# The last two pairs of experts are added by products with ones and zeros, and two pieces of the routing change places

## The chip, the cores and the metric

One core of one Trainium2 chip runs the whole program: TensorE (PE), VectorE (DVE), ScalarE (ACT), GpSimd (POOL) and SyncE (SP, which issues most of the DMA transfers). The metric is the device time of one execution in microseconds, as the median over runs. The kernel before takes 1580.5 us (three runs, 1580.43 to 1587.26).

## The reference

Two blocks work on 2048 tokens of width 512 (4 batches of 512). Every part adds to the residual x:

```
x = x + attention0(layernorm(x), ctx)     # 16 heads, 64 context rows, folded weights
x = x + feedforward0(layernorm(x))        # 2048 hidden, squared relu, layernorm at the end
x = x + attention1(layernorm(x), ctx)     # 16 heads of 32, causal mask
x = x + experts(layernorm(x))             # 64 experts, top 4, at most 64 tokens an expert, and a shared expert
```

The part that matters here is the last one:

```
logits = xn @ w_router.T;  top 4 of 64 experts for each token;  w = softmax(top values)
each expert takes its first 64 tokens, in token order
y[e, slot] = (silu(x_e @ w_gate[e]) * (x_e @ w_up[e])) @ w_down[e] * w[e, slot]
out = x + scatter_add(y to the tokens) + shared expert (silu(xn @ sg) * (xn @ su)) @ sd
```

## The kernel before

The program is one list of units of work, made by `main_plan` (L362 on); every engine walks the same list and takes from each unit the instructions that are its own. So the order of the list is the order of each engine's queue, and semaphores join the engines. The units that the change touches are these.

In attention 1 with routing, `step(g)` runs for g = -3 to 31 (L402). Its units are the scores `s` of step g + 3, the turning of the probabilities `p` of step g + 1 (TensorE transposes into a bank, ScalarE takes the high half, VectorE the low half, L1667), the softmax, in some steps a turned batch `x`, then in steps 9, 11, 17, 19, 25 and 27 the pair `r_exp` and `rc`, then the values `v` of step g (twelve products, from the halves that the previous step made) and the folded values `w`. `rc` is the rank count: five small products (L1179 to L1182) that count, for each token of 256, how many earlier tokens chose the same expert. They wait for GpSimd's mask (L983). VectorE reads them in `rank` (L1582). Turned things share two PSUM banks `tb` in turn: a unit's bank is free when the unit two turns before has been copied out (`own_bank`). At the end of a step `routing` appends `rx` (turn the normalized rows of a tile, L1156) and `rl` (the logits of two tiles, L1168). Behind step 31 the plan writes out the end of the last batch by hand.

In the expert stage 32 pairs q of experts run one after another: `e_gate` and `e_up` (L1237), a unit of the shared expert, `ht` (turn the hidden rows; VectorE copies them out, L1773), `xg` (turn the rows gathered for the next pair) and `ey` (the products with w_down, L1258). ScalarE scales the 128 rows of the pair by their weights (L1503), and GpSimd adds them with an indirect DMA to `sums_d` in device memory (L935), one scatter behind another. `sums_d` holds two tables, one for each half of a pair; the first begins with x. SP keeps seven expert weight slots filled: it loads the next experts when a pair is done with its slot (L891 to L900).

When all 32 scatters have landed, the tail runs (L902 to L907 on SP, L1774 to L1782 on VectorE, L1504 to L1508 on ScalarE): eight groups of 256 tokens, each loaded in two transfers of 512 KB, three groups in flight; VectorE adds the two tables, then the shared expert's rows `r_xt`, 128x1024 each time, and ScalarE's queue stores 512 KB.

Of the kernel before, what the change touches and what calls it, by code (L numbers as in the profile page):

```python
# [17 lines left out]
F32 = mybir.dt.float32  # L18
F32R = mybir.dt.float32r
# [295 lines left out]
PARTS = 3  # L315
# [37 lines left out]
def main_plan():  # L353
# [40 lines left out]
    def step(g):  # L394
# [86 lines left out]
    for b in range(NB):  # L481
        for i in range(IT):
# [3 lines left out]
             ("r_scale", LAST, 3), ("rx", LAST, 3), ("rl", LAST, 0), ("unit", 1), ("r_exp", LAST, 0), ("rc", LAST, 0),  # L486
# [3 lines left out]
    for q in range(QS):  # L490
# [4 lines left out]
        plan += [("ht", q)] + ([("xg", q + 1)] if q + 1 < QS else []) + [("ey", q)]  # L495
# [4 lines left out]
def main_block(nc, d, semaphores, ident, row_consts, base, a_hi, a_lo, kbd_hi, kbd_lo, z_mom, z_xl, z_ld, z_xn,  # L500
# [108 lines left out]
    parts = at("o_parts", 16, [P, PARTS, 2, 2, D])  # L609
    total = at("o_total", 64, [P, PARTS, 2, D])  # L610

# [40 lines left out]
    with ExitStack() as ctx:  # L652
# [16 lines left out]
        (s0_full, mx0_done, s0_free, exp0_done, sum0_done, rc0_done, p0_done, pv0_done, res0_done) = semaphores(  # L669
            *("z_" + n for n in ("s_full", "mx_done", "s_free", "exp_done", "sum_done", "rc_done", "p_done",  # L670
                                 "pv_done", "res_done")))
# [17 lines left out]
         y_full, y_done, scattered, held, added) = semaphores(*("e_" + n for n in (  # L689
             "sh_ld", "unit_full", "unit_act", "unit_dve", "xg_full", "xg_copied", "g_full", "u_full", "sg_done",  # L690
             "h_done", "ht_full", "ht_copied", "y_full", "y_done", "scattered", "held", "added")))
# [3 lines left out]
        part_ld = semaphores(*(f"o_part_ld{i}" for i in range(PARTS)))  # L695
        v20_ld = part_ld[0:2]
        out_stored = semaphores(*(f"o_stored{i}" for i in range(PARTS)))
# [31 lines left out]
        def group(dram, n, first_row):  # L729
            return dram[first_row + n * 2 * P:first_row + (n + 1) * 2 * P, :].rearrange("(g p) d -> p g d", p=P)  # L730

# [4 lines left out]
        def _(sp):  # L736
# [25 lines left out]
            for u in plan:  # L762
# [10 lines left out]
                elif kind == "v0" and u[2] % ST == ST - 1 and u[1] + 1 < NB:  # L773
                    sp.wait_ge(pv0_done, u[1] * M + u[2] + 1)
                    load_v20(u[1] + 1, u[2] // ST)
                elif kind == "res0":
                    b, st = u[1], u[2] - ST
                    n = b * ST + st
                    sp.wait_ge(res0_done, n + 1)
# [86 lines left out]
                elif kind == "s" and u[1:] == (LAST - 1, M - 1):  # L866
                    sp.wait_ge(s_full, LAST * M)
# [5 lines left out]
                elif kind == "v" and u[1:] == (LAST, ST - 1):  # L873
                    sp.wait_ge(pv_done, LAST * M + ST)
# [4 lines left out]
                elif kind == "s" and u[1:] == (LAST, M - 1):  # L879
                    sp.wait_ge(s_full, STEPS)  # L880
# [5 lines left out]
                elif kind == "v" and u[1:] == (LAST, M - 1):  # L886
                    sp.wait_ge(pv_done, STEPS)
# [4 lines left out]
                elif kind == "e_up":  # L892
# [944 lines left out]
```

## Time and profile before

| | |
|---|---|
| median of 3 runs | 1580.5 us |
| the profiled execution | 1583.23 us, span 1581.4 us |
| PE busy | 1450.5 us (92%) |
| DVE, ACT, POOL busy | 683.5, 369.6, 374.6 us |
| mean granted TensorE clock | 0.958 of full speed |
| DMA traffic | 292 MB, mean 185 GB/s |

Busy time is an average over stages: the experts run from about 1136 to 1538 us, and from there to 1581 there is no instruction of TensorE. A row of the timeline gives start, duration, engine, line and operation, and in brackets how long the engine had been idle and what released it.

### The profile page before, as it was taken

To read this page: it belongs to the slowest core of one execution; us is meant where nothing else is said; L and a number is where in the kernel's file an instruction comes from. 1 tells how busy PE (TensorE), PEld (TensorE's weight loads), DVE (VectorE), ACT (ScalarE), POOL (GpSimd) and SP (SyncE) were. 2 spreads that over 40 slices of the span, in tenths; PEclk is the share of its full clock that TensorE was granted. 3 is DMA by queue.
4 is the path that set the end of the run, shared out by engine and by line. 5 is a ranking of instruction groups with operands and counts; after the bars stand their busy time and mean duration, and the time that the engine had idled before them with its cause. 6 is when DMAs were issued, how large, how long until landed. Compare 5 with 4: busy or idle time off the path is not lost.

```text
span 1581.4 us, 18212 instructions
## 1 busy us (share of the span) xinstructions
PE 1450.5 (92%) x7000; PEld 1018.1 (64%) x7000; DVE 683.5 (43%) x1298; ACT 369.6 (23%) x659; POOL 374.6 (24%) x412
## 2 busy tenths in 40 slices
PE   6879999999999999999979989898999999999980
PEld 4548888888888888887756667676444444444430
DVE  4436666574435215235347877675311111111114
ACT  3323222223332212222323323232111111111110
POOL 1001111121215215225313332332222222222210
PEclk9879999998999989999999999999999999999995
DMA  8976345544321001001113311236499999999968
GB/s 247 361 263 154 74 127 140 147 120 138 88 80 53 1 27 54 1 27 42 52 33 130 116 67 54 107 119 279 185 360 398 399 399 399 395 395 398 399 238 323
DMA packets 121302, 292.22 MB, mean 185 GB/s; under 512 B 19200, under 2 KB 36608, under 8 KB 121216
## 3 DMA queue, kind: packets, MB, share of 16 engines
q1 hardware_dynamic: 96368, 240.44, 42.6%
q10 hardware_dynamic: 17680, 33.82, 5.6%
q0 software_dynamic: 7168, 16.78, 4.3%
q8 instruction: 57, 0.93, 0.2%
q14 instruction: 29, 0.24, 0.1%
HBM read 240.41 MB, written 50.59 MB: 184 GB/s over the span
## 4 chain that ended last, share of the span: by engine, by line
PE 70%; DVE 7%; SPq 7%; DMA 4%; issue 2%; POOL 2%; ACT 1%; POOLq 0%; DVEq 0%; ACTq 0%
PE sc L1237 7%; PE tb L116 7%; PE acc L116 7%; PE acc L118 6%; PE acc L117 6%; PE tb L118 6%; PE tb L117 6%; PE acc L1258 4%; PE acc L1215 3%; SPq L744 3%; PE sc L118 3%; PE sc L117 3%; PE sc L116 3%; SPq L747 2%; PE acc L1211 2%
## 5 line engine op out<-in xcount | busy, mean ns | idle before, releaser
L914 POOL TENSOR_TENSOR f_h_lo<-f_h,f_h_hi 128x512 fp32r<-128x512 f32 x64 | 83.0, 1296 | 314.7 <-ACT f_h_hi L1431 314.7
L1770 DVE TENSOR_TENSOR e_h<-e_sg,sc 128x384 f32<-128x384 f32 x32 | 17.7, 554 | 239.7 <-PE sc L1237 239.7
L1679 DVE TENSOR_TENSOR f_h<-f_relu 128x512 f32<-128x512 f32 x64 | 53.5, 837 | 136.6 <-ACT f_relu L1427 131.5
L116 PE MATMUL tb<-f_xt_hi,up_hi 128*128 128x512 f32 x256 | 106.5, 416 | 3.6 <-DVE a_kbd L1710 2.5
L117 PE MATMUL tb<-f_xt_hi,up_lo 128*128 128x512 f32 x256 | 104.4, 408 | 0.0
L118 PE MATMUL tb<-f_xt_lo,up_hi 128*128 128x512 f32 x256 | 104.3, 407 | 0.0
L116 PE MATMUL acc<-dn_hi,f_h_hi 128*128 128x512 f32 x256 | 100.3, 392 | 0.5 <-POOL f_h_lo L914 0.5
L117 PE MATMUL acc<-dn_hi,f_h_lo 128*128 128x512 f32 x256 | 99.8, 390 | 0.0
L118 PE MATMUL acc<-dn_lo,f_h_hi 128*128 128x512 f32 x256 | 99.7, 390 | 0.0
L111 POOL TENSOR_TENSOR e_carriers<-ident 1x1 f32<-1x1 f32 x64 | 23.8, 371 | 310.0 <-ACT e_y L1503 306.1
L1258 PE MATMUL acc<-e_wd,e_ht 128*64 128x512 f32 x384 | 89.5, 601 | 8.2 <-DVE e_ht L1773 8.2
L1237 PE MATMUL sc<-e_wg,e_xgt 128*64 128x384 f32 x512 | 88.2, 487 | 3.7 <-DMA e_wu<-in_L_ffn_w_up 2.8
L1237 PE MATMUL sc<-e_wu,e_xgt 128*64 128x384 f32 x512 | 88.1, 486 | 0.0
L1431 ACT CAST f_h_hi<-f_h 128x512 fp32r<-128x512 f32 x64 | 39.8, 621 | 192.7 <-PE acc L118 135.5
L946 POOL TENSOR_TENSOR z_probs<-z_probs,z_rc 128x512 f32<-128x512 f32 x32 | 34.2, 1070 | 174.7 <-DVE z_rc L1638 174.7
L1237 PEld LDWEIGHTS sc<-e_wg,e_xgt 128*64 128x64 f32 x512 | 37.1, 137 | 56.2 <-issue 53.4
L1427 ACT ACTIVATE f_relu<-tb 128x512 f32<-128x512 f32 x64 | 38.2, 597 | 139.7 <-PE tb L118 139.6
L1237 PEld LDWEIGHTS sc<-e_wu,e_xgt 128*64 128x64 f32 x512 | 37.5, 137 | 45.1 <-issue 43.0
L116 PEld LDWEIGHTS tb<-f_xt_hi,up_hi 128*128 128x128 f32 x256 | 51.3, 201 | 15.4 <-DVE a_kbd L1710 3.3
L1503 ACT ACTIVATE e_y<-acc,e_sweight 128x512 f32<-128x512 f32 x32 | 22.0, 687 | 161.6 <-PE acc L1258 161.6
L118 PEld LDWEIGHTS tb<-f_xt_lo,up_hi 128*128 128x128 f32 x256 | 50.9, 199 | 11.4
L117 PEld LDWEIGHTS tb<-f_xt_hi,up_lo 128*128 128x128 f32 x256 | 51.3, 201 | 10.6
(243 smaller groups left out, 3304.8 us busy)
## 6 DMA issues: line engine op xcount, KB each, us to landing
e_wg<-in_L_ffn_w_gate SPq DMA_DIRECT2D x64, 768.0 KB, 18.5
e_wu<-in_L_ffn_w_up SPq DMA_DIRECT2D x64, 768.0 KB, 21.0
e_wd<-in_L_ffn_w_down SPq DMA_DIRECT2D x64, 768.0 KB, 19.4
v_hi_d<-f_v2hi ACTq DMA_DIRECT2D x16, 512.0 KB, 5.4
v_lo_d<-f_v2lo ACTq DMA_DIRECT2D x16, 512.0 KB, 6.8
z_v_hi<-v_hi_d SPq DMA_DIRECT2D x16, 512.0 KB, 6.8
z_v_lo<-v_lo_d SPq DMA_DIRECT2D x16, 512.0 KB, 10.3
o_parts<-sums_d SPq DMA_DIRECT2D x16, 512.0 KB, 7.8
```

The source lines that it names most:

```text
L116: pe.matmul(out, l_hi, r_hi, start=first, stop=False)
L117: pe.matmul(out, l_lo, r_hi, start=False, stop=False)
L118: return pe.matmul(out, l_hi, r_lo, start=False, stop=last)
L744: sp.dma_start(wu[x % NSLOT][:, :, :], expert("L1_ffn_w_up", x)).then_inc(gu_ld[x % NSLOT], 16)
L914: pool.tensor_tensor(h_lo[:, c % 2, :], h_f[:, :], h_hi[:, c % 2, :].bitcast(F32), ALU.subtract)\
L946: pool.tensor_tensor(pr, pr, rc0[:, n % 2, :].unsqueeze(2).to_broadcast([P, HH, L]), ALU.mult)\
L1215: mm = pe.matmul(out, ws[:, k, i * P:(i + 1) * P], rxt[b][:, k, :], start=(k == 0), stop=(k == KT - 1))
L1237: mm = pe.matmul(out[c, 0:EI], xgt[:, q % 2, k, c], weights[(2 * q + j) % NSLOT][:, k, :], start=(k == 0), stop=(k == KT - 1))
L1258: mm = pe.matmul(yb[c, :], ht[:, t, c], wd[(2 * q + j) % NSLOT][:, t, :], start=(t == 0), stop=(t == IT - 1))
L1427: act.activation(relu[:, :], bank(u), ACT.Relu).then_inc(t_act, 1)
L1431: act.copy(h_hi[:, c % 2, :], h_f[:, :]).then_inc(h_hi_done, 1)
L1679: dve.tensor_tensor(h_f[:, :], relu[:, :], relu[:, :], ALU.mult).then_inc(h_done, 1)
```

## The change

Three things change; the semaphores of the first attention are merged with those of the second to make room for new ones (counts go on from the first to the second).

The last two pairs (LATE = 2) aren't scattered. Their scaled rows stay in SBUF as a high and a low half (`late_hi`, `late_lo`). VectorE makes for each of the two pairs a tile `one_hot` of 128 x 2048 ones and zeros (unit `hot`): a one where the slot's token is the column. TensorE multiplies: for each of 16 tiles of 128 tokens four products of 512 columns (two pairs, two halves) into one of four banks (unit `fin`). The loads of the sums wait for 30 scatters and go to sixteen buffers of their own; GpSimd adds the shared expert's rows to one table's part, VectorE adds both parts (unit `mix`) and then the bank of each tile, and ScalarE's queue stores 256 KB for a tile. `mix 0` and `mix 1` stand in the middle of pair 31, `hot 0` and `hot 1` in pair 30.

The rank counts stand behind the values of their step. In the last batch the first logits stand ahead of the last turned rows.

```
@@ main_plan, step(g)
-        n = g - ST - 4
-        if n >= 0 and n % M < ST and n % HALF == 1:
-            out += [(kind, n // M, n % M // HALF) for kind in ("r_exp", "rc")]
         if g >= 1 and (g - 1) % M >= ST:
             out.append(("res", *divmod(g - 1, M)))
         if g >= 0:
             out.append(("v", *divmod(g, M)))
+        n = g - ST - 4
+        if n >= 0 and n % M < ST and n % HALF == 1:
+            out += [(kind, n // M, n % M // HALF) for kind in ("r_exp", "rc")]
@@ main_plan, end of the last batch
-             ("r_scale", LAST, 3), ("rx", LAST, 3), ("rl", LAST, 0), ("unit", 1), ...
+             ("r_scale", LAST, 3), ("rl", LAST, 0), ("rx", LAST, 3), ("unit", 1), ...
@@ main_plan, pairs
-        plan += [("ht", q)] + ([("xg", q + 1)] if q + 1 < QS else []) + [("ey", q)]
+        plan += [("hot", 0)] if q == QS - LATE else [("mix", 0)] if q == QS - 1 else []
+        plan += [("ht", q)] + ([("xg", q + 1)] if q + 1 < QS else [])
+        plan += [("hot", 1)] if q == QS - LATE else [("mix", 1)] if q == QS - 1 else []
+        plan.append(("ey", q))
+    for n in range(GROUPS):
+        plan += [("fin", 2 * n), ("fin", 2 * n + 1)] + ([("mix", n + 2)] if n + 2 < GROUPS else [])
@@ SP
-                elif kind == "e_up":
+                elif kind == "e_up" and 2 * u[1] + NSLOT < NE:
...
-                elif kind == "ey":
+                elif kind == "ey" and 2 * u[1] + NSLOT < NE:
...
-            sp.wait_ge(scattered, QS * 16)
-            for n in range(NT // 2):
-                if n >= PARTS:
-                    sp.wait_ge(added, 2 * (n - PARTS + 1))
+            sp.wait_ge(scattered, (QS - LATE) * 16)
+            sp.wait_ge(u_full_s, len(UNITS) - ST)
+            for n in range(GROUPS):
+                if n == 6:
+                    sp.wait_ge(y_full, QS - 1)
                 for j in range(2):
-                    sp.dma_start(parts[:, n % PARTS, j, :, :], group(sums_d, n, j * ROWS)).then_inc(part_ld[n % PARTS], 16)
+                    sp.dma_start(part[n][j][:, :, :], group(sums_d, n, j * ROWS)).then_inc(part_ld[n], 16)
@@ GpSimd
-                elif kind == "ey":
+                elif kind == "ey" and u[1] < QS - LATE:
...
+                elif kind == "mix":
+                    n = u[1]
+                    pool.wait_ge(part_ld[n], 32 + (NB * 64 if n < 2 else 0))
+                    pool.wait_ge(u_act, by("gd", len(UNITS)) if n // 2 == LAST else by("gd", len(UNITS) - ST))
+                    pool.tensor_tensor(part[n][1][:, :, :], part[n][1][:, :, :],
+                                       rxt[n // 2][:, n % 2 * 2:n % 2 * 2 + 2, :], ALU.add).then_inc(mixed_pool, 1)
@@ TensorE
+            def late_rows(t):
+                out = late_banks[t % 4]
+                if t >= 4:
+                    pe.wait_ge(summed, t - 3)
+                for i in range(LATE):
+                    if t == 0:
+                        pe.wait_ge(hot_made, i + 1)
+                        pe.wait_ge(late_done, i + 1)
+                        pe.wait_ge(lo_made, i + 1)
+                    rows = one_hot[:, i, 2 * t:2 * t + 2, :].rearrange("p a c -> p (a c)")
+                    pe.matmul(out, rows, late_hi[:, i, :], start=(i == 0), stop=False)
+                    mm = pe.matmul(out, rows, late_lo[i][:, :], start=False, stop=(i == LATE - 1))
+                mm.then_inc(late_full, 1)
@@ ScalarE
+                    if n < QS - LATE:
...
+                    else:
+                        act.activation(late_hi[:, n % 2, :], yb, ACT.Copy, scale=slot_weight[:, n:n + 1])\
+                            .then_inc(late_done, 1)
+                elif kind == "fin":
+                    t = u[1]
+                    act.wait_ge(summed, t + 1)
+                    act.dma_start(d["out"][t * P:(t + 1) * P, :], part[t // 2][0][:, t % 2, :]).then_inc(out_stored, 16)
@@ VectorE, make_slots
                     r = slice(j * CAP, (j + 1) * CAP)
+                    dve.tensor_copy(late_tok[r, :], tok_f[:, NE - 2 * LATE + j::2]).then_inc(shift_in, 1)
...
+                dve.tensor_scalar(sixty_four[:, :], eid[:, 0:T // NE], float(NE), None, ALU.mult).then_inc(shift_in, 1)
+                dve.wait_ge(shift_in, 3)
+                for i in range(LATE):
+                    dve.tensor_tensor(late_shift[:, i, :], late_tok[:, i:i + 1].to_broadcast([P, T // NE]),
+                                      sixty_four[:, :], ALU.subtract).then_inc(shift_done, 1)
@@ VectorE, the units
+                elif kind == "hot":
+                    i = u[1]
+                    dve.wait_ge(y_full, QS - LATE)
+                    dve.wait_ge(shift_done, LATE)
+                    dve.tensor_tensor(one_hot[:, i, :, :], eid[:, :].unsqueeze(1).to_broadcast([P, T // NE, NE]),
+                                      late_shift[:, i, :].unsqueeze(2).to_broadcast([P, T // NE, NE]), ALU.is_equal)\
+                        .then_inc(hot_made, 1)
+                elif kind == "ey" and u[1] >= QS - LATE:
+                    n, i = u[1], u[1] - (QS - LATE)
+                    dve.wait_ge(late_done, i + 1)
+                    dve.scalar_tensor_tensor(out=late_lo[i][:, :], in0=yb, scalar=slot_weight[:, n:n + 1],
+                                             in1=late_hi[:, i, :].bitcast(F32), op0=ALU.mult, op1=ALU.subtract).then_inc(lo_made, 1)
+                elif kind == "mix":
+                    n = u[1]
+                    dve.wait_ge(mixed_pool, n + 1)
+                    dve.tensor_tensor(part[n][0][:, :, :], part[n][0][:, :, :], part[n][1][:, :, :], ALU.add)\
+                        .then_inc(mixed, 1)
+                elif kind == "fin":
+                    t = u[1]
+                    dve.wait_ge(mixed, t // 2 + 1)
+                    dve.wait_ge(late_full, t + 1)
+                    dve.tensor_tensor(part[t // 2][0][:, t % 2, :], part[t // 2][0][:, t % 2, :], late_banks[t % 4],
+                                      ALU.add).then_inc(summed, 1)
```

## Rows read from the trace of the kernel before

**Rows 1.** The page, chain that ended last: share of the span by engine.

```profile
PE 70%; DVE 7%; SPq 7%; DMA 4%; issue 2%; POOL 2%; ACT 1%; POOLq 0%; DVEq 0%; ACTq 0%
```

**Rows 2.** Busy by stretch: length, engines (instructions), PE clock, DMA share, GB/s.

```profile
1400.00:1450.00 50.00, 49.06 (x240) 21.70 (x238) 7.50 (x13) 6.79 (x12) 11.41 (x16) 1.00 1.03 397
...
1540.00:1560.00 20.00, 0.00 (x0) 0.00 (x0) 7.35 (x6) 0.00 (x0) 0.78 (x1) 0.55 0.85 274
1560.00:1581.40 21.40, 0.00 (x0) 0.00 (x0) 12.25 (x10) 0.00 (x0) 0.00 (x0) 0.50 0.89 344
```

**Rows 3.** Timeline of the end: start, duration, engine, line [idle before, releaser].

```profile
1513.61 1.59 POOL L935 DMA_INDIRECT sums_d<-e_y,e_scatter  x1 [0.16 <-issue]
...
1534.64 0.56 DVE L1773 COPY e_ht<-tb 128x384 f32<-128x384 f32 x1 [2.55 <-PE tb L1246]
...
1538.10 0.69 ACT L1503 ACTIVATE e_y<-acc,e_sweight 128x512 f32<-128x512 f32 x1 [3.21 <-PE acc L1258]
...
1543.80 24.48 SPq L907 DMA_DIRECT2D o_parts<-sums_d  x16
1549.26 1.23 DVE L1778 TENSOR_TENSOR o_total<-o_parts 128x1024 f32<-128x1024 f32 x1 [14.06 <-DMA o_parts<-sums_d]
...
1576.87 1.23 DVE L1781 TENSOR_TENSOR o_total<-o_total,r_xt 128x1024 f32<-128x1024 f32 x1
```

**Rows 4.** Timeline of TensorE, first rank count of steps 9, 11, 25.

```profile
917.16 0.23 PE L1179 MATMUL tb<-r_seen,r_ones 128*128 128x64 bf16 x1 [2.25 <-DVE a_pt_lo L1667]
...
939.20 0.19 PE L1179 MATMUL tb<-r_seen,r_ones 128*128 128x64 bf16 x1 [1.97 <-issue]
...
1058.47 0.19 PE L1179 MATMUL tb<-r_seen,r_ones 128*128 128x64 bf16 x1 [1.26 <-issue]
```

**Rows 5.** Line 935, the 32 scatters, from issue to landing.

```profile
DMA to landing us min/median/max: 4.5/8.6/9.3
```

**Rows 6.** Busy by stretch: the last weights and first sums land.

```profile
1522.00:1523.00 1.00, 0.83 (x8) 0.63 (x8) 0.81 (x2) 0.44 (x1) 0.00 (x0) 1.00 1.01 424
1526.00:1527.00 1.00, 0.88 (x6) 0.57 (x8) 0.00 (x0) 0.33 (x1) 0.43 (x2) 1.00 0.27 111
1548.00:1550.00 2.00, 0.00 (x0) 0.00 (x0) 0.74 (x1) 0.00 (x0) 0.00 (x0) 0.50 0.99 350
```

**Rows 7.** Groups of VectorE: out<-in, shapes, count, busy, mean ns, idle.

```profile
L1730 DVE TENSOR_TENSOR a_xr<-acc,a_xr 128x512 f32<-128x512 f32 x16 | 10.8, 674 | 0.0
...
L1778 DVE TENSOR_TENSOR o_total<-o_parts 128x1024 f32<-128x1024 f32 x8 | 9.8, 1225 | 23.0 <-DMA o_parts<-sums_d 22.9
...
L1565 DVE TENSOR_TENSOR r_hot<-r_eid,r_idxf 128x512 f32<-128x512 f32 x8 | 5.5, 693 | 0.3
```

**Rows 8.** Timeline of TensorE, two neighbouring fp32r products.

```profile
707.33 0.39 PE L116 MATMUL tb<-f_xt_hi,up_hi 128*128 128x512 f32 x1
707.56 0.39 PE L117 MATMUL tb<-f_xt_hi,up_lo 128*128 128x512 f32 x1
```

**Rows 9.** Line 1695 (ns min/median/max), and the page's first group.

```profile
L1695 DVE TENSOR_TENSOR f_y<-f_y,f_xr x16: 647/1759/1770, 492.8 to 890.8; 128x512 f32<-128x512 f32 x16
...
L914 POOL TENSOR_TENSOR f_h_lo<-f_h,f_h_hi 128x512 fp32r<-128x512 f32 x64 | 83.0, 1296 | 314.7 <-ACT f_h_hi L1431 314.7
```

**Rows 10.** Timeline of TensorE before pair 0, eight plain fp32 products.

```profile
1131.59 3.60 PE L1215 MATMUL acc<-r_xt,s_wu 128*128 128x512 f32 x8
```

**Rows 11.** Timeline of VectorE in step 11.

```profile
939.01 0.68 DVE L1667 TENSOR_TENSOR a_pt_lo<-tb,a_pt_hi 128x512 fp32r<-128x512 f32 x1
...
940.63 0.64 DVE L1582 TENSOR_TENSOR r_ranked<-r_hot,tb 128x512 f32<-128x512 f32 x1
```

**Rows 12.** Timeline of VectorE in step 17.

```profile
992.59 0.68 DVE L1667 TENSOR_TENSOR a_xt_lo<-tb,a_xt_hi 128x512 fp32r<-128x512 f32 x1
```

**Rows 13.** Timeline of TensorE, last turned rows and first logits.

```profile
1104.46 0.72 PE L1156 MATMUL tb<-ident,r_n 128*128 128x128 f32 x4 [0.85 <-DVE r_n L349]
1105.02 1.90 PE L1168 MATMUL tb<-r_wr,r_xt 128*128 128x64 f32 x16
```

More of the change, by code:

```diff
@@ L608, in main_block @@
     carriers = at("e_carriers", 153.5, [1, 2 * QS])
-    parts = at("o_parts", 16, [P, PARTS, 2, 2, D])
-    total = at("o_total", 64, [P, PARTS, 2, D])
+    one_hot = at("o_onehot", 16, [P, LATE, T // NE, NE], F32R)
+    part = [[at(f"o_part{n}_{j}", kb, [P, 2, D]) for j, kb in enumerate(kbs)] for n, kbs in enumerate((
+        (82, 86), (90, 94), (98, 102), (106, 110), (114, 154), (32, 36), (126, 130), (134, 138)))]
+    late_hi = at("o_yhi", 122, [P, LATE, D], F32R)
+    late_lo = [at("o_ylo0", 150, [P, D], F32R), at("o_ylo1", 146, [P, D], F32R)]
+    sixty_four, late_tok = at("o_sixty_four", 144.25, [P, T // NE]), at("o_tok", 144.375, [P, LATE])
+    late_shift = at("o_shift", 144, [P, LATE, T // NE])
     up_d = d["L0_ffn_up_w"].rearrange("(k p) i -> p k i", p=P)
@@ L688, in main_block @@
         (sh_ld, u_full_s, u_act, u_dve, xg_full, xg_copied, g_full, u_full, sg_done, eh_done, ht_full, ht_copied,
[L689 removed]
+         y_full, y_done, scattered, held, late_done, shift_in, shift_done, hot_made, lo_made, mixed_pool, mixed,
+         late_full, summed) = semaphores(*("e_" + n for n in (
              "sh_ld", "unit_full", "unit_act", "unit_dve", "xg_full", "xg_copied", "g_full", "u_full", "sg_done",
[L691 removed]
+             "h_done", "ht_full", "ht_copied", "y_full", "y_done", "scattered", "held", "late_done",
+             "shift_in", "shift_done", "hot_made", "lo_made", "mixed_pool", "mixed", "late_full", "summed")))
         gu_ld = f_w_ld + semaphores(*(f"e_gu_ld{s}" for s in range(NRING, NSLOT)))
@@ L694, in main_block @@
         gathered = semaphores(*(f"e_gathered{i}" for i in range(3)))
-        part_ld = semaphores(*(f"o_part_ld{i}" for i in range(PARTS)))
+        part_ld = semaphores(*(f"o_part_ld{n}" for n in range(GROUPS)))
         v20_ld = part_ld[0:2]
-        out_stored = semaphores(*(f"o_stored{i}" for i in range(PARTS)))
+        (out_stored,) = semaphores("o_stored")
         ACT_FREES, DVE_FREES = ("up", "rx"), ("x0", "q0", "p0", "fx", "kv", "x", "q", "p", "w", "rc", "rt")
@@ L1502, in _ @@
                         act.wait_ge(scattered, (n - 1) * 16)
-                    act.activation(y[:, n % 2, :], yb, ACT.Copy, scale=slot_weight[:, n:n + 1]).then_inc(y_done, 1)
-            for n in range(NT // 2):
-                act.wait_ge(added, 2 * (n + 1))
-                act.dma_start(group(d["out"], n, 0), total[:, n % PARTS, :, :]).then_inc(out_stored[n % PARTS], 16)
-            for i in range(PARTS):
-                act.wait_ge(out_stored[i], 16 * len(range(i, NT // 2, PARTS)))
+                    if n < QS - LATE:
+                        act.activation(y[:, n % 2, :], yb, ACT.Copy, scale=slot_weight[:, n:n + 1]).then_inc(y_done, 1)
+                    else:
[5 more added lines that the diff above has]
+                    act.dma_start(d["out"][t * P:(t + 1) * P, :], part[t // 2][0][:, t % 2, :]).then_inc(out_stored, 16)
+            act.wait_ge(out_stored, NT * 16)
         @block.vector
```

116 lines of the change are left out of this document (56 added, 60 removed).

## The prediction

> **What bounds the kernel now.** I read the chain of waits first: 70% of the span goes back through TensorE [rows 1], so time is won only where TensorE waits, or behind its last product. The table of busy time by stage then shows two different kernels. In the expert stage TensorE is busy for 49 of 50 us and the DMA engines are full; from 1540 on TensorE has no instruction at all, while the DMA engines go on at 274 to 344 GB/s [rows 2]. The timeline of the end says what this tail is. Pair 31's values are scaled at 1538.10, the first load of the sums at 1543.80, the first addition runs at 1549.26, and the last one starts at 1576.87, takes 1.23 us and ends at 1578.10, 3.3 us before the span does [rows 3]. So 1581.4 - 1538.1 = 43.3 us lie behind the last product. Last I looked for waits of TensorE in the second attention, where the routing is: it idles 1.26 to 2.25 us ahead of every rank count inside the steps [rows 4] (three of six; the count at 990.30 repeats the first row, those at 1010.76 and 1075.70 the second).
>
> All times below are on the clock of this profiled execution. It took 1583.2 us, 1.8 more than its span, and 2.7 more than the median of the runs, 1580.5; I subtract savings from the span and carry them over to the median.
>
> **The tail: when the loads can start.** Loading 8 MB of sums now waits for scatter 31. Afterwards it waits for scatter 29, issued at 1513.61 [rows 3]. Scatters land 4.5 to 9.3 us after issue, median 8.6 [rows 5]; under full DMA I take the median, 1522.2. In SP's queue nothing else stands in front (its waits for pairs 29 to 31 go), but the weights of pair 31 are ahead on the same DMA queue: traffic is 424 GB/s at 1522 and down to 111 at 1526 [rows 6]. I put the end of the weights at 1525.5. In the old tail the first group (1.05 MB) was usable 5.5 us after its issue [rows 3], and the loads then ran at 350 GB/s [rows 6], 2.9 us a group. So group 0 is in at about 1529, group 4 at 1540.6, and the last three, which share the DMA engines with stores, at about 1544.5, 1549 and 1553.5. The DMA engines, with little to move between 1526 and 1544 today, are used then: 12.6 MB (8.4 of loads, 4.2 of stores) from 1525.5 on end at 1555 by the 424 and at 1562 by the 344 GB/s [rows 2, 6], about with VectorE, below.
>
> **The tail: products.** Scaling keeps its 0.69 us (to 1538.8), the low half on VectorE is like its 0.67 us sum of a PSUM bank and SBUF [rows 7]: about 1539.55. The first tile needs two more products, so its sum starts at 1540.1. There are 16 tiles of 4 products; products of this type stand 0.227 us apart at the full clock (2.4 GHz) [rows 8], so 0.45 at half (1.2). That makes 0.9 or 1.8 us a tile, 14.5 or 29 us in all.
>
> **The tail: VectorE.** 16 sums of 128x512 from PSUM at 0.67 plus 0.03 gap, 11.2 us; six additions of 128x1024 behind pair 31 at 1.23 plus 0.02, 7.5 us [rows 7]. 1540.1 + 18.7 = 1558.8. So VectorE, not TensorE at full clock, paces the tail. GpSimd adds the shared expert's rows for each group: 1.30 us for 512 columns [rows 9], about 2.5 for 1024, as fast as the groups arrive. But its additions and VectorE's collide: VectorE's addition of two SBUF operands takes 0.65 us at best and 1.76 at the median, where GpSimd's affine steps run beside it [rows 9]. That is 1.1 us for 512 columns, up to 2.2 for 1024. With the arrivals above, GpSimd's additions of groups 4 to 7 fall behind 1540, and three of the six VectorE additions meet one, half covered on average: 3 x 1.1 = 3.3. End of the last sum 1562.1, store 3.3 as now: 1565.4. The bounds of this cost are 0 and 6 x 2.2 = 13.2; I take the lower part, because GpSimd waits for arrivals as long as it works.
>
> **The tail: what is put into the last two pairs.** The two one-hot tiles (128x2048) have no row; 512 columns of the same comparison take 0.69 and each further 512 cost 1.23 - 0.67 = 0.56 us [rows 7], so 2.3 us each, at worst 4 x 0.69 = 2.8. The first stands ahead of turning pair 30's hidden rows on VectorE, in the 2.55 us that it idles there in every pair [rows 3]; the second lies under pair 30's own products. Cost 0, at worst 0.5. The addition of group 0 ("mix 0") stands ahead of VectorE's copy of pair 31's hidden rows, due at 1534.64 [rows 3], and that copy holds TensorE's last twelve products. Group 0 in at 1529, GpSimd done at 1531.5, VectorE free at 1534.64 - 2.55 = 1532.1, done at 1533.4 alone or 1535.5 beside GpSimd's group 1: I charge 0.9 us, between 0 and 3 if the group is 2 us later. Five small operations more behind the slot tables (two ahead of the first gather, 0.2 us) are hidden under the shared unit that runs till 1135.2 [rows 10]; uncovered they cost 0.2. Two scatters go, which the last stores no longer follow. Tail: 1565.4 + 0.9 = 1566.3 against 1581.4, **15.1 us saved**.
>
> The Trainium skill (SBUF — State Buffer, Who interferes with whom) speaks against splitting these additions: a VectorE instruction with two SBUF inputs is locked out for the whole of a GpSimd instruction that reads SBUF, and the reverse. The 0.65 against 1.76 us agree. By it every addition could find the other engine's in its way; the sum would be that of rival A, 1568 by the lock alone.
>
> **Rank counts.** They stand in steps 9, 11, 17, 19, 25 and 27. In steps 11, 19 and 27 TensorE idles 1.97 us, in 25 1.26, in 9 and 17 2.25 [rows 4]. The twelve products of the step's values need only the previous step's halves, so they can run first: 12 x 0.227 = 2.72 us [rows 8], longer than every one of these waits. What is late next? VectorE reaches its use of the counts at 940.63; the counts would now end about 937.2 + 2.7 + 0.15 = 940.1, so its queue isn't held. The folded values ("w") follow at once and need the bank that the turned probabilities used, free at 939.7 (939.01 + 0.68) [rows 11]: fine. I take off 0.3 us for the next query projection, which is held by VectorE's chain: 3 x 1.65 = 5.0, and 1.0 for step 25. In steps 9 and 17 a turned batch stands between, and "w" needs that one's bank, which VectorE frees at 992.59 + 0.68 = 993.27 [rows 12], while the old values ended there too (counts at 990.30, 0.15 of their own, 2.72 of values: 993.2). The wait only moves from the counts to "w". I count 0 (step 9 could give 1.5: its values ran at half clock behind the idle). Sum **6.0 us**, bounds 0 and 11.7 (all six waits). The moved unit issues no DMA, and GpSimd's and SP's order is not touched.
>
> **First logits.** TensorE waits 0.85 us at 1104.46 for the last normalized rows; the logits of the first half (1.9 us) need none of it [rows 13]. They fill it, and unit 1 starts **0.8 us** earlier. Bounds 0 and 1.4 (VectorE's choice of experts starts 1.4 us earlier).
>
> Both savings reach the end, because the weight stream restarts with pair 0: slots are full before, and everything behind shifts alike. Merged semaphores cost nothing, as each count is only reached later.
>
> **Sum.** 15.1 + 6.0 + 0.8 = 21.9. Span 1581.4 - 21.9 = 1559.5; median 1580.5 - 21.9 = 1558.6.
>
> **Rivals.**
> A. The two engines shut each other out in every late addition, or TensorE runs the tail at half clock. Then the end is 1540.1 + 11.2 + 6 x 3.45 = 1572.0 by the lock, or 1540.1 + 29 + 0.7 = 1569.8 by the clock; with the store 1575.3 or 1573.1. Tail saving 6.1 to 8.3, total 12.9 to 15.1; median about 1566.5. For it: the 1.76 us is the median of that row, and TensorE would idle some 35% of the time at VectorE's pace. Against: GpSimd's additions depend on arrivals, four fall early. Chance 25%. The rule quoted above from the Trainium skill (SBUF — State Buffer, Who interferes with whom) leads to this case's lock.
> B. Nothing collides and the waits go entirely: tail 19.3 (end 1558.8 + 3.3), routing 9, logits 0.8: 29 us, 1551.5. For it: loads may come faster than 350 GB/s. Chance 13%.
> C. The reordering doesn't do what it says: counts merely wait elsewhere, VectorE takes over the pace. Total 15.5, 1565. Chance 8%.
> D. Slower: TensorE becomes the bound with the products. The whole tail hangs on 64 products x p. It is slower than before from 1540.1 + 64p + 4.0 = 1581.4 + 6.8 on, that is p = 0.69 us. Eight plain fp32 products of this width take 3.6 us [rows 10], 0.43 apart at full clock; at half clock that is 0.86, 55 us, and the median 1591. Against: this operand type stands at 0.227 [rows 8]. Chance 3%.
> Forecast: 51%.
>
> **How the numbers follow.** The range reaches from B, 1551.5 and a little, to A with half of what C takes away: 1550 to 1572. The forecast's own range is 1554 to 1563. About 0.5% (8 us) can be told from no change. Faster by over 0.5% needs under 1572.6: the forecast, B, C and nearly all of A, 0.92. Within: 0.05. Slower: 0.03.
>
> **What would show it.** Loads of the sums from about 1515 (1522 less the 6.8 already won), before the last pair; no idle of TensorE at the counts of steps 11, 19, 25, 27, a new one of some 2.4 us at "w" in 9 and 17; VectorE's additions of 128x1024 at 1.23 in half the cases and 2 to 3.5 in the others; TensorE's clock at 1.0 or 0.5 in the tail; 27 to 29 us from the last scaling to the end, where 43.3 are now. I am wrong if the loads of the sums slow the weights of pair 31, if mix 0 holds the last pair for more than 3 us, or if the span in front of the expert stage shrinks by less than 4 us.

## The result: 1563.9 us, faster, with the tail as forecast and little from the routing

Four runs of the changed kernel took 1563.94 us in the median (1563.17 to 1568.51), four of the kernel before beside them 1583.16: a ratio of 0.9887, 95% interval 0.9856 to 0.9917. A second set gave 1563.07 against 1583.55, 0.9871 (0.9837 to 0.9904). The profiled execution took 1564.48, its span is 1562.6: 18.8 us less than before, where 21.9 were forecast. The rest of the 5.3 us between 1558.6 and 1563.9 is the base: the three runs on which the forecast stood gave 1580.5; with a fourth the median of the kernel before is 1583.2, and later sets of it gave 1582.4 to 1583.6.

The timeline of the end answers to [rows 3] (start, duration, engine, line, [idle before, releaser]):

```profile
1518.69 17.80 SPq L920 DMA_DIRECT2D o_part<-sums_d  x16
...
1527.99 2.35 POOL L1036 TENSOR_TENSOR o_part<-o_part,r_xt 128x1024 f32<-128x1024 f32 x1 [16.16 <-DMA o_part<-sums_d]
1530.65 21.13 POOL L1036 TENSOR_TENSOR o_part<-o_part,r_xt 128x1024 f32<-128x1024 f32 x7 [0.31 <-DMA o_part<-sums_d]
...
1533.86 3.37 DVE L1838 TENSOR_TENSOR o_part<-o_part,o_part 128x1024 f32<-128x1024 f32 x1 [1.31 <-POOL o_part L1036]
1535.44 0.69 ACT L1545 ACTIVATE o_yhi<-acc,e_sweight 128x512 fp32r<-128x512 f32 x1 [3.21 <-PE acc L1281]
1537.14 0.74 DVE L1833 SCALAR_TENSOR_TENSOR o_ylo<-acc,e_sweight,o_yhi 128x512 fp32r<-128x512 f32 x1
1538.03 0.76 PE L1295 MATMUL sc<-o_yhi,o_onehot 128*128 128x512 f32 x1 [1.97 <-DVE o_ylo L1833]
1538.59 0.63 PE L1296 MATMUL sc<-o_ylo,o_onehot 128*128 128x512 f32 x1
...
1539.33 0.69 DVE L1844 TENSOR_TENSOR o_part<-o_part,sc 128x512 f32<-128x512 f32 x1 [1.45 <-PE sc L1296]
1541.64 1.22 DVE L1838 TENSOR_TENSOR o_part<-o_part,o_part 128x1024 f32<-128x1024 f32 x1
1543.97 2.23 DVE L1838 TENSOR_TENSOR o_part<-o_part,o_part 128x1024 f32<-128x1024 f32 x1
...
1556.31 1.21 DVE L1838 TENSOR_TENSOR o_part<-o_part,o_part 128x1024 f32<-128x1024 f32 x1
1558.64 1.27 DVE L1844 TENSOR_TENSOR o_part<-o_part,tb 128x512 f32<-128x512 f32 x2
```

VectorE's rows of 128x1024 are the pair sums (the two parts of a group), those of 128x512 the closing sums (a tile's bank on top). The last scaling stands at 1535.44, and the span ends 27.2 us later, where 43.3 were before. The first of the loads goes out at 1518.69, ahead of pair 31's products. From 1541 on VectorE runs without a gap. The busy table by stretch (engines in the order PE, PEld, DVE, ACT, POOL; then TensorE's granted clock, DMA share, GB/s) shows who is the bound:

```profile
1538.00:1540.00 2.00, 1.97 (x5) 1.61 (x6) 0.67 (x1) 0.00 (x0) 2.00 (x2) 0.50 1.05 387
1544.00:1560.00 16.00, 11.11 (x44) 7.57 (x42) 15.91 (x18) 0.00 (x0) 7.78 (x3) 1.00 0.60 226
```

VectorE is busy for 15.91 of the last 16 us; TensorE for 11.11, and the DMA engines for 60%, where they were at 85 to 89% in the old tail [rows 2]. The first products run at half clock (0.50, the level of 1.2 GHz) behind the 1.97 us of waiting; those from 1544 on are at the full 2.4 GHz.

In front, the waits of TensorE answer to [rows 4, 13]:

```profile
919.80 1.72 PE L1168 MATMUL tb<-a_wo,a_vbd 64*128 64x512 f32 x2 [2.37 <-DVE a_xt_lo L1716]
...
990.38 1.12 PE L1168 MATMUL tb<-a_wo,a_vbd 64*128 64x512 f32 x2 [2.36 <-DVE a_xt_lo L1716]
...
1059.11 0.75 PE L1176 MATMUL tb<-ident,r_n 128*128 128x128 f32 x4 [1.74 <-DVE r_ranked L1625]
...
1095.02 1.10 PE L1176 MATMUL tb<-ident,r_n 128*128 128x128 f32 x4 [2.96 <-DVE r_n L350]
1095.92 6.18 PE L1235 MATMUL acc<-r_xt,s_wg 128*128 128x512 f32 x8
1101.93 1.90 PE L1188 MATMUL tb<-r_wr,r_xt 128*128 128x64 f32 x16
1103.66 0.68 PE L1176 MATMUL tb<-ident,r_n 128*128 128x128 f32 x4
```

The waits of steps 11, 19 and 27 are gone. Those of 9 and 17 now stand ahead of the weights "w" (2.37 and 2.36). That of step 25 stands ahead of the turned rows (1.74; they need the bank from which VectorE reads the rank counts, L1625). Before unit 0 of the shared expert TensorE waits 2.96, and the unit then takes 6.18 us instead of the 3.60 that it took before. The wait itself is no longer than it was, as the same place in the kernel before shows:

```profile
1099.44 0.72 PE L1156 MATMUL tb<-ident,r_n 128*128 128x128 f32 x4 [2.91 <-DVE r_n L349]
1100.01 3.60 PE L1215 MATMUL acc<-r_xt,s_wg 128*128 128x512 f32 x8
```

### The profile page after: what moved, and what is told of

The parts are those of the page before. It is cut to its first block, busy times and chain, and to the rows that moved or that the text cites. A ratio compares the mean times of both kernels' runs of the same rounds, so it can differ in the third digit from the quotient of the medians.

```text
span 1562.6 us, 18388 instructions
## 1 busy us (share of the span) xinstructions
PE 1469.1 (94%) x7064; PEld 1034.3 (66%) x7064; DVE 694.3 (44%) x1315; ACT 369.8 (24%) x659; POOL 394.9 (25%) x416
## 3 DMA queue, kind: packets, MB, share of 16 engines
q1 hardware_dynamic: 96368, 240.44, 43.3%
## 4 chain that ended last, share of the span: by engine, by line
PE 76%; DVE 9%; issue 3%; POOL 2%; ACT 1%; DMA 1%; DVEq 0%; POOLq 0%; ACTq 0%
PE sc L1257 10%; PE tb L116 7%; PE tb L118 6%; PE tb L117 6%; PE acc L116 6%; PE acc L118 6%; PE acc L117 6%; PE acc L1235 5%; PE acc L1281 5%; PE sc L118 3%; PE sc L117 3%; PE sc L116 3%; PE acc L1231 2%; PE tb L1050 1%; PE tb L1168 1%
## 5 line engine op out<-in xcount | busy, mean ns | idle before, releaser
L1281 PEld LDWEIGHTS acc<-e_wd,e_ht 128*64 128x64 f32 x384 | 24.7, 136 | 50.8 <-issue 36.5
```

What stands on the lines that cost most here:

```text
L1281: mm = pe.matmul(yb[c, :], ht[:, t, c], wd[(2 * q + j) % NSLOT][:, t, :], start=(t == 0), stop=(t == IT - 1))
```

## Experiments

One profile of each kernel, read at the same four instructions, gives the lengths of the two stretches. "Routing" is from the first logits of step 9 to pair 0's gate products; "tail" is from the start of the last scaling to the end of the span. The medians are over all timed runs; the ratio, with its interval, is to runs of the kernel before that were made beside each.

```
kernel                          routing   tail   median   ratio to before (95%)
before                           226.0    43.3   1582.8   1
changed                          223.5    27.2   1563.9   0.9887 (0.9856 to 0.9917)
changed, again                   225.3    26.9   1563.1   0.9871 (0.9837 to 0.9904)
e1  tail only                    226.1    27.2   1567.4   0.9886 (0.9861 to 0.9911)
e2  rank counts only             225.1    43.8   1583.3   1.0003 (0.9986 to 1.0019)
e3  first logits only            223.5    43.1   1581.4   0.9988 (0.9973 to 1.0003)
e4  three of the counts          221.9    27.2   1561.1   0.9853 (0.9834 to 0.9872)
e5  no sums on GpSimd            225.3    22.0   (profiled once)
e7  rows by products             223.6    27.8   1565.6   0.9895 (0.9859 to 0.9931)
e8  logits earlier               223.2    27.2   1561.4   0.9862 (0.9841 to 0.9883)
e10 scaling later                215.7    27.3   1559.4   0.9855 (0.9832 to 0.9878)
e9  e8 and e10                   215.4    27.2   1556.2   0.9829 (0.9798 to 0.986)
e11 GpSimd done early            225.2    23.6   1561.2   0.9877 (0.9852 to 0.9902)
e12 e9 and e11                   213.3    23.7   1550.7   0.9812 (0.9786 to 0.9837)
```

Single executions of one kernel lie up to 16 us apart (the changed kernel, 1551.9 to 1567.8 in its second set), so differences of 2 us between medians count little alone; the stretches of the profiles say where they come from.

### Each part alone

**e1_tail_only**: the changed kernel with both pieces of the routing in their old places.

> The changed kernel with the rank counts and the first logits in their places of before: only the last two pairs' new tail is left. Theory 1 (the tail gives what was forecast, the routing less): the span ends about 27 us behind the last scaling, as in the changed kernel, against 43.3 before, while everything ahead of the last scaling is as before; 16 us less than before, about 1567, and some 3 us slower than the whole change. Theory 2 (the later rank counts hold VectorE and give nothing, so that the whole change would be better without them): 1564 or less, as fast as the whole change. Theory 3 (the tail gave 15 as forecast, and the routing the rest): the same 1567 to 1568, but the last scaling then no earlier than before and the end 28 us behind it.

Routing 226.1 as before, tail 27.2, ratio 0.9886: theory 1. The whole change is at 0.9887. Within the intervals everything that can be measured of it comes from the tail. Theory 3's figures for the tail (28, and 1567 to 1568) are as near to the time; the 27.2 decides for theory 1.

**e2_counts_only**: the kernel before with

```
-        if n >= 0 and n % M < ST and n % HALF == 1:      (ahead of "res" and "v")
+        if n >= 0 and n % M < ST and n % HALF == 1:      (behind "v")
             out += [... for kind in ("r_exp", "rc")]
```

> The kernel before with the rank counts alone moved behind the values of their step (the tail and the first logits as before). Theory 1 (about 2.2 us each in steps 11, 19, 27, minus 1.4 each in steps 17 and 25, and the first unit of the shared expert at half clock behind a longer idle stretch, minus 2.6): TensorE about 4.4 us earlier at the end of step 27 and 1.5 to 2 us earlier at the end, about 0.998 to 0.999 of the time before; if the first unit keeps its full clock, 4.4 us, 0.997. Theory 2 (moved waits give nothing at all): 1.000 and no lead at step 27. The forecast's own terms: 6.0 us, 0.996.

1.0003: theory 2 holds for the time, the forecast's 6 us (0.996) is outside the interval. Its mechanism, no lead at all, is wrong: the waits of steps 11, 19 and 27 are gone in this trace too. Steps 9, 17 and 25 and unit 0 take most of it back: the lead is 1.1 us at the end of step 27, where theory 1 had 4.4, and over the stretch 0.9 us are left.

**e3_logits_only**: the kernel before with `("rl", LAST, 0)` ahead of `("rx", LAST, 3)`.

> The kernel before with the first logits alone ahead of the last turned rows. Theory 1 (the term of 0.8 us was right): the last turned rows no longer wait, TensorE 0.8 to 1.0 us earlier from there to the end, 0.9994 of the time before. Theory 2 (the swap only pays where the rank counts run earlier): 0 to 0.2 us, 1.000.

At the rank counts behind unit 1 TensorE is 0.86 us further ahead than at those of step 27, as theory 1 says. The stretch is 2.5 us shorter, because the payload products (the next that wait for GpSimd) and unit 2 behind them, slow in the profile of before (3.08 and 4.18 us), were fast in this one (1.93 and 3.70). The time, 0.9988 with 1 inside its interval, can't tell 0.8 us from nothing.

### Where the routing's gain went

**e4_counts_three**: the changed kernel, with

```
+        if n % M == 1:        # steps 9, 17, 25: ahead of the values, as before
+            out += counted
...
+        if n % M == 3:        # steps 11, 19, 27: behind them
+            out += counted
```

> The changed kernel with the rank counts of steps 9, 17 and 25 back ahead of the residual sums and the values, as before; only those of steps 11, 19 and 27 stay behind the values. Theory 1 (in steps 17 and 25 the move only carried the idle stretch to a later instruction and cost 1.4 us each): the two losses go, TensorE is 6.5 to 7.3 us ahead of before at the end of step 27 instead of 4.4, and the time is 1561 to 1562, if the half clock of the first unit costs the same 2.6 us there. Theory 2 (all six moves pay, or the two late ones cost nothing that stays): the same time as the changed kernel or 0.5 us more, 1564.

The time is what theory 1 gave, the lead is not: 4.9 us at the end of step 27 once the 1.6 that it had before step 9 are taken off. Step 25 is the clean part. With the counts ahead, TensorE waits in two pieces and the clock stays up:

```profile
1054.09 0.19 PE L1202 MATMUL tb<-r_seen,r_ones 128*128 128x64 bf16 x1 [1.26 <-issue]
1058.54 0.75 PE L1179 MATMUL tb<-ident,r_n 128*128 128x128 f32 x4 [0.24 <-DVE r_ranked L1628]
...
1058.00:1062.00 4.00, 3.76 (x23) 3.09 (x23) 3.86 (x9) 1.76 (x3) 1.45 (x1) 1.00 0.35 131
```

In the changed kernel TensorE waits in one piece, 1.74 us, and the clock falls behind it (granted clock, third number from the end: 0.64):

```profile
1059.00:1063.00 4.00, 3.89 (x18) 3.60 (x19) 3.86 (x10) 1.36 (x3) 1.45 (x1) 0.64 0.53 157
```

So it is in every profile at this step: the seven with one wait of 1.74 lost the clock, the seven with 1.26 and 0.24 (the kernel before, e1, e3, e4, e9, e10, e12) kept it. Step 17 went the other way. In its old order, and with the old wait of 2.25 us, it kept the full clock in the profiles of before, e1 and e3, and lost it here (0.86 from 980 to 990). So the wait's length doesn't settle where the clock falls.

**e10_scale_later**: the changed kernel, with step 25's counts back ahead of the values, and

```
-        if n >= 0 and n % M < ST: out.append(("r_scale", n // M, n % M))
+        if n % M != 3: out += scaled
         for b in range(1, NB): out += [("x", b, k) ...]
+        if n % M == 3: out += scaled      # steps 9 and 17: behind the turned rows
```

> The changed kernel, with the rank counts of step 25 back ahead of the values, and in steps 9 and 17 the scaling of the normalised rows moved behind the low half of the next batch's turned rows on VectorE, so that the bank which the next query weights wait for is freed 1.2 us earlier. Theory 1 (in these steps TensorE waits for VectorE's order, not for its amount of work): the wait of 2.37 us ahead of the weights falls to about 1.1 in steps 9 and 17, step 25 no longer loses 1.5; 4 us less than the changed kernel, 1560. Theory 2 (VectorE is full there, so that each order only chooses where TensorE waits): the weights wait less, but as much is waited at the next turned rows; step 25 alone gains, 1562.5.

```profile
983.76 1.12 PE L1175 MATMUL tb<-a_wo,a_vbd 64*128 64x512 f32 x2 [0.92 <-DVE a_xt_lo L1723]
985.21 0.75 PE L1183 MATMUL tb<-ident,r_n 128*128 128x128 f32 x4 [0.33 <-DVE r_ranked L1632]
...
986.00:998.00 12.00, 12.00 (x72) 9.44 (x71) 6.48 (x14) 3.45 (x6) 2.49 (x2) 1.00 0.42 146
```

Theory 1: the 2.36 us fall to 0.92 and 0.33 more, so VectorE's order was the cause and not its load. What follows step 17 runs at full clock; the changed kernel's granted clock was 0.79 from 990 to 998. In step 9 the same short waits, 0.92 and 0.32, were followed by half clock all the same (0.59 from 915 to 919). Median 1559.4, where 1560 was expected. The profiled execution is the fastest of the five, 1552.9, and better than that (215.7): at the same instructions it gains 1.0 us on the changed kernel in step 9, 2.6 in step 17, 1.5 up to step 27 and 2.7 behind it, where the clock was kinder than in most executions.

**e8_logits_earlier**: the changed kernel, with the first logits one place further ahead.

```
-("r_stats", LAST, 3), ("rx", LAST, 2), ("unit", 0), ("r_scale", LAST, 3), ("rl", LAST, 0), ("rx", LAST, 3)
+("r_stats", LAST, 3), ("rl", LAST, 0), ("rx", LAST, 2), ("unit", 0), ("r_scale", LAST, 3), ("rx", LAST, 3)
```

> The changed kernel, with the first logits of the last batch moved one place further, ahead of the turned rows of tile 2, into the 2.96 us in which TensorE waited there. Theory 1 (a third of the missing gain is unit 0 of the shared expert at half clock behind that wait): the wait falls to about 1.1 us, unit 0 takes 3.6 us instead of 6.2, TensorE is 2.6 to 4.3 us earlier at the next payload product, 1560 to 1561. Theory 2 (the stores of the normalised rows, which the last two tiles' scaling waits for, set this stretch): unit 0 may be fast, but the wait only moves to the turned rows of tile 3, 0 to 1 us, 1563 to 1564.

```profile
1094.06 1.97 PE L1188 MATMUL tb<-r_wr,r_xt 128*128 128x64 f32 x16 [0.77 <-ACT r_xt L1513]
1096.16 0.72 PE L1176 MATMUL tb<-ident,r_n 128*128 128x128 f32 x4
1096.72 3.60 PE L1235 MATMUL acc<-r_xt,s_wg 128*128 128x512 f32 x8
1101.13 0.72 PE L1176 MATMUL tb<-ident,r_n 128*128 128x128 f32 x4 [0.81 <-DVE r_n L350]
```

Theory 1: one wait of 2.96 becomes three of 0.77, 0.1 and 0.81, unit 0 is back at 3.60, and from the payload products of step 27 to the next ones it is 28.4 us (1081.07 to 1109.47) instead of 32.1 (1079.83 to 1111.96). A part is as theory 2 said: 0.81 us are now waited at the last tile. The median is 1.7 to 2.5 us less than the changed kernel's. The stretch as a whole shows only 223.2, because in this execution the clock took 3.1 us more in steps 9 to 19 than in the changed kernel's first profile.

**e13_after_again**: the changed kernel unchanged.

> The changed kernel once more, unchanged, for a second profile and more times. Theory 1 (the half clock behind the wait of 2.96 us ahead of unit 0, and behind the waits of 2.36 us in steps 9 and 17, belongs to this order of work): unit 0 again well above 3.6 us, at 5 to 6.2, and the weights of steps 9 and 17 again at half clock; 1563 to 1565. Theory 2 (where the clock falls is chance of the execution): unit 0 at 3.6 us and other stretches slow instead, the waits themselves as before; the same time.

```profile
1097.18 1.10 PE L1176 MATMUL tb<-ident,r_n 128*128 128x128 f32 x4 [2.97 <-DVE r_n L350]
1098.08 4.56 PE L1235 MATMUL acc<-r_xt,s_wg 128*128 128x512 f32 x8
```

The waits repeat to 0.01 us; the price behind them doesn't. Of five profiles with this routing (two of the changed kernel, e5, e7, e11) unit 0 took 6.18, 4.56, 4.54, 6.18 and 4.65 us, never 3.60, and the stretch was 0.7 to 0.8 us shorter than before in three, 2.5 in two. So theory 1 holds for the fall, theory 2 for its size.

Set beside the other profiles, unit 0 shows what the fall goes with. With all rank counts in their old places it took 3.60 us in three of three (before, e1, e3), behind waits of 2.91, 3.13 and 3.17 us. With the counts moved, three of them or all six, and no logits ahead of unit 0 (the five above, e2, e4, e10), it took 4.54 to 6.18 us in eight of eight, behind waits of 2.79 to 3.33. With the logits ahead of it, it was back at 3.60 in three of three (e8, e9, e12). The waits of the first two sets are alike; what differs is the order of work in front of them.

### The tail

**e5_no_pool_sums**: GpSimd's additions left out, VectorE's pair sums wait for `part_ld` alone.

> The changed kernel, with the shared expert's rows left out of the last sums: GpSimd adds nothing at the end, VectorE's eight pair sums wait for the loads alone. Theory 1 (VectorE is the bound of the tail and GpSimd beside it stretches four of its eight pair sums, one from 1.2 to 3.4 us ahead of the last low half, three from 1.2 to 2.2 us in the late queue): all eight at 1.2 us, the low half of the last pair 1.0 us earlier, 3.0 us off the late queue, the end 23.2 us behind the start of the last scaling instead of 27.2. Theory 2 (TensorE's products or the loads and stores set the tail, and VectorE's long sums lie beside them): the end stays within half a microsecond of 27.2 behind the last scaling.

The group of pair sums on VectorE (busy, mean ns), first in the changed kernel, then here:

```profile
L1838 DVE TENSOR_TENSOR o_part<-o_part,o_part 128x1024 f32<-128x1024 f32 x8 | 14.9, 1861 | 2.3 <-POOL o_part L1036 2.3
```

```profile
1535.16 1.22 DVE L1832 TENSOR_TENSOR o_part<-o_part,o_part 128x1024 f32<-128x1024 f32 x1
1538.14 0.69 ACT L1539 ACTIVATE o_yhi<-acc,e_sweight 128x512 fp32r<-128x512 f32 x1 [3.20 <-PE acc L1275]
1539.76 0.47 PE L1289 MATMUL sc<-o_yhi,o_onehot 128*128 128x512 f32 x1 [1.00 <-DVE o_ylo L1827]
...
L1832 DVE TENSOR_TENSOR o_part<-o_part,o_part 128x1024 f32<-128x1024 f32 x8 | 9.7, 1218 | 0.0
```

Theory 1, and more than it: the tail is 22.0, so GpSimd beside VectorE costs 5.2 us, not 4.0. The pair sums ahead of and behind the last low half give 1 and 3; the last 1.2 come from TensorE, which waits 1.00 instead of 1.97 us and starts its products at full clock.

That last part is no gain by itself. In the second profile of the changed kernel (e13, the first two rows) and in e4 (the last two) the first products ran at full clock with GpSimd's additions in place:

```profile
1538.06 0.47 PE L1295 MATMUL sc<-o_yhi,o_onehot 128*128 128x512 f32 x1 [1.00 <-DVE o_ylo L1833]
1553.09 2.73 DVE L1838 TENSOR_TENSOR o_part<-o_part,o_part 128x1024 f32<-128x1024 f32 x1
...
1535.17 0.47 PE L1298 MATMUL sc<-o_yhi,o_onehot 128*128 128x512 f32 x1 [1.96 <-DVE o_ylo L1836]
1537.49 2.55 DVE L1841 TENSOR_TENSOR o_part<-o_part,o_part 128x1024 f32<-128x1024 f32 x1
```

The tails were 26.9 and 27.2 all the same: five of the six late pair sums met GpSimd in e13 and four in e4, for 4.9 and 4.3 us, where the first profile has three and 3.0. So what the tail gains at its start it loses again to GpSimd.

**e7_rows_by_products**: groups 0, 1, 6 and 7 get the shared expert's rows from TensorE (`pe.matmul(bank, ident, rxt[t // 4][:, t % 4, :])` ahead of their tiles' products).

> The changed kernel, with the shared expert's rows of groups 0, 1, 6 and 7 added by TensorE (a product with the identity ahead of the others of its tile, those of tiles 0 to 3 in the idle stretch ahead of the first product); GpSimd adds groups 2 to 5 only and is done some 4 us after the last scaling. Theory 1 (VectorE bound, stretched by GpSimd): no pair sum above 1.3 us behind the last low half, the products not at half clock at the start, since TensorE no longer idles there; 16 closing sums at 0.60 and 6 pair sums at 1.14 make 16.4 us, the end 22 to 23.5 us behind the start of the last scaling instead of 27.2, and about 1559.5. Theory 2 (TensorE is the bound there): eight further products of 0.45 us lengthen the tail by up to 3.6 us, 1564 to 1567.

```profile
1535.85 1.98 PE L1288 MATMUL sc<-r_xt,ident 128*128 128x512 f32 x4
1537.67 1.88 PE L1288 MATMUL tb<-r_xt,ident 128*128 128x512 f32 x4
...
1542.05 2.39 POOL L1037 TENSOR_TENSOR o_part<-o_part,r_xt 128x1024 f32<-128x1024 f32 x1 [0.32 <-DMA o_part<-sums_d]
...
1540.58 0.69 DVE L1858 TENSOR_TENSOR o_part<-o_part,sc 128x512 f32<-128x512 f32 x1 [3.15 <-PE sc L1307]
1542.12 3.40 DVE L1852 TENSOR_TENSOR o_part<-o_part,o_part 128x1024 f32<-128x1024 f32 x1
...
1560.66 0.69 DVE L1858 TENSOR_TENSOR o_part<-o_part,tb 128x512 f32<-128x512 f32 x1 [1.09 <-PE tb L1307]
```

No gain, 27.8: theory 2 in its time. A plain fp32 product of this width is two records of 0.45 us, 0.9 a product, not 0.45. Four of them hold the first tile (VectorE waits 3.15 for it), four the last ones (1.09). GpSimd still met one pair sum, 3.40 us.

**e11_tail**: second halves first in the queue, GpSimd on groups 1, 2, 4, 5, 6, TensorE on 0, 3, 7.

```
+LOADS = ((1, 1), (0, 0), (0, 1), (2, 1), (1, 0), (4, 1), (5, 1), (2, 0), ...)
-            for n in range(GROUPS):
-                for j in range(2):
+            for n, j in LOADS:
```

> The changed kernel with a tail in which GpSimd is done early: it adds the shared expert's rows for groups 1, 2, 4, 5 and 6 alone, whose second halves are loaded first, and TensorE adds those of groups 0, 3 and 7 (two products with the identity fall into the idle stretch ahead of the first product, the four others take 0.9 us each, where TensorE is up to four tiles ahead). Theory 1 (GpSimd beside VectorE's pair sums is what the tail pays): one pair sum of the late queue, or none, is still stretched, the end 22.5 to 24 us behind the start of the last scaling instead of 27.2, about 1560. Theory 2 (the four products or the new order of the loads take over): a wait of VectorE for TensorE or a load of 2 us and more, the end 25 to 27 behind.

```profile
1543.12 2.74 POOL L1040 TENSOR_TENSOR o_part<-o_part,r_xt 128x1024 f32<-128x1024 f32 x1 [4.21 <-DMA o_part<-sums_d]
...
1542.41 1.22 DVE L1854 TENSOR_TENSOR o_part<-o_part,o_part 128x1024 f32<-128x1024 f32 x1
1544.74 2.20 DVE L1854 TENSOR_TENSOR o_part<-o_part,o_part 128x1024 f32<-128x1024 f32 x1
1546.87 1.27 DVE L1860 TENSOR_TENSOR o_part<-o_part,tb 128x512 f32<-128x512 f32 x2
...
1556.20 0.69 DVE L1860 TENSOR_TENSOR o_part<-o_part,tb 128x512 f32<-128x512 f32 x1 [0.47 <-PE tb L1310]
```

Theory 1: 23.6, one late pair sum stretched, TensorE late by 0.47 at the end only. The median, 1561.2, moved by 1.9 to 2.7 where the tail gave 3.5.

### Together

**e9_front** (e8 and e10) and **e12_both** (e9 and e11).

> The changed kernel with both re-orderings of the routing together: rank counts of step 25 back ahead of the values and the scaling of steps 9 and 17 behind the low half of the turned rows, and the first logits of the last batch ahead of the turned rows of tile 2. Theory 1 (each takes away a wait of its own, and the clock then stays up): the 4.5 us of the one and the 2.5 us of the other add up, 7 us less than the changed kernel, 1556 to 1558. Theory 2 (with one wait gone the clock holds by itself, so that the second gives only what it saves in waiting, or the stores of the normalised rows become the bound): no better than the one alone, 1559 to 1560.

> The re-ordered routing and the tail with GpSimd done early, both together, nothing left out. Theory 1 (the two stretches lie one behind the other and add up): 10 to 11 us less than the changed kernel, 1552 to 1554, 0.981 of the time before. Theory 2 (the clock gives part of it back in either stretch): 1556 to 1558.

1556.2 and 1550.7: theory 1 both times (e12 is 1.3 us better still than its figure); what e8 and e10 take away adds up in the medians, and so do the two stretches. e12 is 12 to 13 us under the changed kernel and faster than e9 and e11. In its stretch from 915 to 1130 the granted clock is 0.99; in the changed kernel it is 0.95, with TensorE busy for less:

```profile
915.00:1130.00 215.00, 203.62 (x1052) 146.39 (x1051) 144.36 (x346) 60.90 (x104) 68.72 (x97) 0.99 0.38 142
```

```profile
915.00:1130.00 215.00, 200.75 (x1010) 147.23 (x1010) 144.30 (x344) 60.40 (x103) 67.67 (x97) 0.95 0.37 138
```

## Why the prediction was right about the tail and wrong about the routing

**The tail: 15.1 forecast, 16.1 measured.** The time from the last scaling to the end was put at 28.2 and is 27.2. The loads, the hidden one-hot tiles (2.28 us each, 2.3 forecast), VectorE as the bound and TensorE's 0.227 us at full clock came as worked out. Four terms were off in the first profile, and that they nearly cancel is luck:

- The first sum starts 3.9 us behind the scaling, not 2.0, and the second has to wait 1.0 more. The pair sum of group 1 was not in the sum: beside GpSimd it took 3.37 us and held the last low half for 1.0. The clock was taken as full here and was half.
- The closing sums stand 0.60 us apart, not 0.70: 1.6 less.
- The six late pair sums with their collisions take 9.8, not 10.8. Three met GpSimd, as forecast, at 1.0 us each.
- The store took 2.7 instead of 3.3, and the 0.9 for group 0's addition was not paid.

So collisions were mis-sized: 3.3 forecast, 5.2 by e5 against the first profile and 4.9 against the second. Three late meetings were the count of one execution; the second had five, and a tail of 26.9. Rival A's mechanism is in the traces; all six late additions met in none. Rivals B and D fell: B by the collisions, D because the products are of the type that stands at 0.227 us. D's price was misread: the eight records of [rows 10] are four products, so a plain fp32 product takes 0.9 us at full clock, above the 0.69 from which D made the change slower.

**Rank counts: 6.0 forecast, 0 to 1 us measured alone** (e2). Steps 11, 19 and 27 gave 2.1 to 2.2 us each, more than the 1.65. The prediction named as a sign of being wrong that the span in front of the expert stage shrinks by less than 4 us; the stretch shrank by 2.5 and, in the second profile, 0.7. The failed steps:

- "1.0 for step 25". The question "what is late next" was asked of the weights, not of the turned rows behind them, which need the bank that the rank counts free on VectorE. The wait moved there, in one piece, and the clock fell: 1.5 us lost instead of 1.0 won (e4 keeps 1.00 there).
- "In steps 9 and 17 I count 0". The wait did move to "w", 2.37 against the forecast 2.4. Step 9 gave 0.4, step 17 lost 1.3 with the clock; in the second profile they lost 1.2 and 2.7.
- The arrival at the last batch. TensorE came 4.1 us earlier than before to a wait that stayed as long (2.96 for 2.91), and unit 0 behind it, at full clock before, lost 2.6 to half clock (1.0 in the second profile). The sum had no term for this; e8 gives TensorE 2.0 us of work there, and the loss is gone.

Together in the changed kernel's first profile: 6.45 + 0.4 - 1.3 - 1.5 - 2.6 + 0.8 for the logits + 0.25 from a clock kinder behind them = 2.5 us of 6.8. This was rival C's result for the routing, at 8%, with another cause: VectorE did not take over the pace, since e10 gets most of it back by order alone. **First logits: 0.8 forecast, 0.86 in e3, 0.8 here.** Right.

The forecast's own span, 1554 to 1563, was left by 1 us: 3.1 us less saving than forecast, and 2 to 3 us from a base of three runs.

What stays open: why the clock fell behind 2.25 us of waiting at step 17 in e4 and not in before, e1 and e3, and at unit 0 behind 2.96 us and not behind 2.91. In the five profiles with the changed routing it fell at the same four places, steps 9, 17 and 25 and unit 0; for how long differed by execution.

## What to carry to other kernels

When a wait is moved, ask what the engine does behind the place where it now stands: one wait of 1.7 to 3 us cost TensorE up to 2.6 us more at half clock, while pieces of at most 1.3 us cost nothing in steps 17 (e10) and 25 (e4) and at unit 0 (e8). It is no rule: in step 9 of e10 the clock fell behind short pieces too, and at unit 0 of the kernel before 2.91 us in one piece cost nothing. Before moving work behind a wait, look whether a short exchange on the engine that releases it (a scaling behind a low half, e10) takes the wait away. Where VectorE and GpSimd both add from SBUF, let one of them be done before the other's queue becomes the bound, by ordering the loads for it.

## What the runs showed of the hardware

- A sum of two SBUF operands on VectorE and one on GpSimd run one behind the other. In e7 GpSimd's ends at 1542.05 + 2.39 = 1544.44 and VectorE's, begun at 1542.12, at 1545.52, 1.08 later; in e11 at 1545.86 and 1546.94, again 1.08. Alone, VectorE's takes 1.22. Its sum of PSUM and SBUF at 1539.33 in the changed kernel takes 0.69 us in the midst of GpSimd's additions, and 0.69 in e5 without them. The Trainium skill (SBUF — State Buffer, Who interferes with whom) says that a VectorE instruction with two SBUF inputs contends with a GpSimd instruction that reads SBUF, and that one with a single SBUF input does not (outside its two-port modes). The traces agree. In both meetings the price is about what was left of GpSimd's instruction: 2.2 us with 2.3 left, 1.0 with 1.1 left.
- A plain fp32 product of 512 columns takes 0.9 us at full clock in two records of 0.45 (e7); an fp32r one 0.227. Rival D's 0.43 us was half a product.
- The length of a wait does not tell whether the clock falls. It fell behind 1.74 to 2.97 us in the changed kernel, and in step 9 of e10 behind 0.92 and 0.32; it stayed at 1.00 behind 2.25 at step 17 and 2.91 ahead of unit 0 in the kernel before, and behind 3.17 there in e3. At the start of the tail it fell behind 1.97 in the changed kernel and not behind 1.96 in e4.
